# A mixture-of-experts decoder layer: the weight subtractions of a tile spread over three places, the rounding of w2 ahead of the eviction, a later owners' list

## What was changed

Three things are reordered. (1) VectorE subtracts w1 at the head of a routed tile, w3 after it has formed the gated product and the next tile's remainder, and w2 at the end as before; the one semaphore of the "up" weights becomes two, TensorE waits for w3's just before its product with w3, and the registers of the next tile are loaded on VectorE right behind w3's place (for the first tile, ahead of the last shared half's turn). (2) ScalarE rounds w2 ahead of the eviction of the tile before, after the same wait for `s_dn`. (3) The last steps of the owners' list leave stage 9 for stage 10, where the fill of table 0 was; that fill goes to the next half, beside fill 1; one step of the list, the doubled count, is dropped.

```diff
@@ -462,8 +462,8 @@
         turn = se("turn", [P, E])
         live = se("live", [P, 3])
         total_f = se("total_f", [P, 1])
-        who_f = se("who_f", [P, 3 * E])
-        who_i = se("who_i", [1, 3 * E], I32)
+        who_f = se("who_f", [P, 2 * E])
+        who_i = se("who_i", [1, 2 * E], I32)
 
 
         stW = ctx.enter_context(ExitStack())
@@ -495,7 +495,7 @@
         s_ys = [sem("s_ys0"), sem("s_ys1")]
         s_gat = [sem(f"s_gat{i}") for i in range(3)]
         s_cc = sem("s_cc")
-        NLOW, NPLACE = 47, 53
+        NLOW, NPLACE = 42, 48
         assert NT % FG == 0
 
         s_tx = sem("s_tx")
@@ -512,7 +512,8 @@
         s_dn = sem("s_dn")
 
         s_whi = sem("s_whi")
-        s_wlo = sem("s_wlo")
+        s_w1lo = sem("s_w1lo")
+        s_w3lo = sem("s_w3lo")
         s_w2lo = sem("s_w2lo")
         s_zero = sem("s_zero")
         s_sca = sem("s_sca")
@@ -535,7 +536,7 @@
         assert MERGED % 2 == 0 and MERGED < (B - 1) * ST
         FILLS = {}
         for i_ in range(NT):
-            at_ = (0, 1, 2, 2, 3, 3, 4, 4, 5, 5, 6, 6, 7, 7, 8, 8)[i_]
+            at_ = (1, 1, 2, 2, 3, 3, 4, 4, 5, 5, 6, 6, 7, 7, 8, 8)[i_]
             FILLS.setdefault((MERGED + 2 + at_ // 2, at_ % 2), []).append(i_)
 
         def shared(eng, half, between=None):
@@ -632,8 +633,8 @@
                     sp.wait_ge(s_who, 1)
                 e = sp.value_load(who_i[0:1, q:q + 1], min_val=0, max_val=E - 1)
                 downs = sp.value_load(who_i[0:1, E + q:E + q + 1], min_val=1, max_val=E + SH)
-                ups = sp.value_load(who_i[0:1, 2 * E + q:2 * E + q + 1], min_val=2, max_val=2 * (E + SH))
-                sp.wait_ge(s_wlo, ups)
+                sp.wait_ge(s_w1lo, downs)
+                sp.wait_ge(s_w3lo, downs)
                 sp.wait_ge(s_wup, 32 * (q + SH))
                 apart(sp)
                 weights(sp, s_wup, [(w1_r[:, par], w1_v[:, bass.ds(e, 1)]), (w3_r[:, par], w3_v[:, bass.ds(e, 1)])])
@@ -940,15 +941,14 @@
                 if not is_last(j, RT):
                     high_x(j + (NT + 1), 1 - par)
                 after = tile_facts(act, j + 1) if j + 1 < RT else None
+
+                act.wait_ge(s_dn, j + NH)
+                if_first(act, facts, split, DOWN)
                 if not is_first(j):
                     evacuate(j - 1, 1 - par)
-                if is_first(j):
-                    act.wait_ge(s_dn, NH)
-                if_first(act, facts, split, DOWN)
                 return after
 
             def evacuate(j, par):
-                act.wait_ge(s_dn, j + (NH + 1))
                 if j >= 2:
 
                     act.wait_ge(s_sca, 16 * (j - 1))
@@ -1060,8 +1060,10 @@
                 pe.wait_ge(s_gat[place(j)], 16 * (j // 3) + 16)
                 transposed(place(j))
 
-            def up(par, buf):
+            def up(par, buf, both=None):
                 for t, w in ((psUA, w1_s), (psUB, w3_s)):
+                    if both is not None and w is w3_s:
+                        pe.wait_ge(s_w3lo, both)
                     for c in range(C):
                         for n, (a_, b_) in enumerate(SPLIT):
                             mm = pe.matmul(t[:, 0:F], xgT[:, par, a_, c * P:(c + 1) * P], w[:, buf, b_, c, :],
@@ -1097,7 +1099,8 @@
                     if s == 0:
                         pe.wait_ge(s_xe, n + 1)
                     if n == 0:
-                        pe.wait_ge(s_wlo, 2 * (s + 1))
+                        pe.wait_ge(s_w1lo, s + 1)
+                        pe.wait_ge(s_w3lo, s + 1)
 
                     if not (is_first(n) and s == 0):
                         pe.wait_ge(s_hm, SH * n + s)
@@ -1144,9 +1147,9 @@
 
                 before, regs = state
 
-                pe.wait_ge(s_wlo, regs[0] * 2)
+                pe.wait_ge(s_w1lo, regs[0])
                 pe.wait_ge(s_xe, j + (NT + 1))
-                up(par, bass.ds(regs[1], 1))
+                up(par, bass.ds(regs[1], 1), regs[0])
                 after = registers(j + 1) if j + 1 < RT else None
                 if not is_last(j, RT):
                     gathered(j + 1)
@@ -1342,7 +1345,7 @@
                     raw, hi, lo = parts(buf)[n]
                     dve.wait_ge(s_whi, e * 3 + (n + 1))
                     apart(dve)
-                    dve.tensor_tensor(lo, raw, hi.bitcast(F32), ALU.subtract).then_inc(s_wlo if n in UP else s_w2lo, 1)
+                    dve.tensor_tensor(lo, raw, hi.bitcast(F32), ALU.subtract).then_inc((s_w1lo, s_w3lo, s_w2lo)[n], 1)
 
             def totals():
 
@@ -1383,11 +1386,14 @@
                 link(dve.tensor_copy(turn[:, :], bysize[:, :]))
 
                 link(dve.tensor_tensor(same, outer(turn[:, :]), inner(turn[:, :]), ALU.is_gt))
+
+            def owner_list():
+
+                inner, outer, same, more = ordered()
                 link(dve.tensor_tensor(more, inner(turn[:, :]), jrow[:, 0:E, :].to_broadcast([P, E, E]), ALU.is_equal))
                 link(dve.tensor_tensor(more, more, inner(jrow[:, 0:E, 0]), ALU.mult))
                 link(dve.tensor_reduce(who_f[:, 0:E], more, AX.X, ALU.add))
                 link(dve.tensor_scalar(who_f[:, E:2 * E], jrow[:, 0:E, 0], 1.0, live[:, 2:3], ALU.add, ALU.min))
-                link(dve.tensor_scalar(who_f[:, 2 * E:3 * E], who_f[:, E:2 * E], 2.0, None, ALU.mult))
                 dve.tensor_copy(who_i[:, :], who_f[0:1, :]).then_inc(s_who, 1)
 
             def places():
@@ -1496,9 +1502,8 @@
                 for stage in {(MERGED, 1): [totals], (MERGED + 1, 0): [sizes], (MERGED + 1, 1): [places, matches],
                               (MERGED + 2, 0): [slots], (NT - 2, 1): [sources], (NT - 1, 0): [owners]}.get((n, s), []):
                     stage()
-                if (n, s) != (MERGED + 2, 0):
-                    for m in FILLS.get((n, s), []):
-                        filled(m)
+                for m in FILLS.get((n, s), []):
+                    filled(m)
 
             def behind_gate(n, s):
                 if (n, s) == (MERGED + 1, 0):
@@ -1506,9 +1511,11 @@
                 elif (n, s) == (MERGED + 1, 1):
                     matched()
                 elif (n, s) == (MERGED + 2, 0):
-                    filled(0)
+                    owner_list()
                 elif (n, s) == (NT - 1, 0):
                     firsts()
+
+            first_facts = []
 
             def low_x(n, par):
                 dve.wait_ge(s_xhi, n + 1)
@@ -1551,17 +1558,20 @@
                     low_x(n + 1, 1 - par)
                 if s == 0 and not is_first(n):
                     summed(n - 1, 1 - par)
+                if is_last(n, NT) and s == SH - 1:
+                    first_facts.append(tile_facts(dve, 0))
                 turned(SH * n + s)
                 if is_last(n, NT) and s == SH - 1:
                     split(SH, 0, DOWN)
 
             def one(j, par, facts):
-                if_first(dve, facts, split, UP)
+                if_first(dve, facts, split, UP[0:1])
                 weighted(j)
                 if not is_last(j, RT):
                     low_x(j + (NT + 1), 1 - par)
                 if is_first(j):
                     summed(NT - 1, 1 - par)
+                if_first(dve, facts, split, UP[1:2])
                 after = tile_facts(dve, j + 1) if j + 1 < RT else None
                 turned(j + NH)
                 if_first(dve, facts, split, DOWN)
@@ -1822,7 +1832,7 @@
 
 
             shared(dve, half, between)
-            tiles(dve, one, tile_facts(dve, 0))
+            tiles(dve, one, first_facts[0])
 
             cc = [0]
```

## The computation

```python
x = layernorm(x + attn(x)); x = layernorm(x + xattn(x, fside, ctx))   # [2048, 512]
...
DIM, INTER, E, TOPK, N_SHARED = 512, 352, 16, 4, 2
scores = sigmoid(xf @ gate_w.T)          # top 4 of 16 experts, from 2 of 4 groups, with expert_bias
...
h = silu(einsum('td,edh->teh', xf, w1)) * einsum('td,edh->teh', xf, w3)
y = einsum('teh,ehd,te->td', h, w2, cw)  # cw: normalised weights of the chosen experts
z = silu(xf @ sw1) * (xf @ sw3) @ sw2    # two shared experts, side by side
out = layernorm(x + y + z)
```

## Where the time went without the edit

| | before |
|---|---|
| time, median of 3 runs | 1420.31 us (1411.0 to 1420.84) |
| profiled execution: its own time | 1418.7 us |
| its span | 1417.0 us |
| TensorE (matmul) busy | 1302.9 us, 92% |
| VectorE busy | 859.7 us, 61% |
| ScalarE busy | 428.9 us, 30% |
| granted TensorE clock, mean | 0.959 of full speed |
| share of TensorE in the chain that ended last | 69% |

### One profiled run, no edit

The page is one execution under the profiler, slowest core; times in us unless marked ns, Lnnn a source line. Parts: engine busy times, 40 slices in busy tenths (PEclk is TensorE's granted clock), DMA queues, the critical chain, the costliest instruction groups (busy, mean ns, idle before and its releaser), DMA issues.

```text
span 1417.0 us, 23908 instructions
## 1 busy us (share of the span) xinstructions
PE 1302.9 (92%) x7287; PEld 971.0 (69%) x7295; DVE 859.7 (61%) x1458; ACT 428.9 (30%) x639; POOL 394.2 (28%) x492
## 2 busy tenths in 40 slices
PE   7998898978999899979999899999999999999991
PEld 3554455534554455458888788899999999898991
DVE  2443687578776877698757887434443344647434
ACT  1123134411442243523220012223232233535323
POOL 1022002400151003300010492343444344443442
PEclk9898999999999999989999999999999999999996
DMA  8351334206222434420010140644654455669647
GB/s 288 93 142 46 121 88 138 89 5 203 75 75 74 130 79 120 160 68 31 31 60 30 45 153 31 198 78 80 144 137 78 83 141 137 182 165 292 133 95 261
DMA packets 89218, 162.22 MB, mean 114 GB/s; under 512 B 8480, under 2 KB 29472, under 8 KB 89072
## 3 DMA queue, kind: packets, MB, share of 16 engines
q1 hardware_dynamic: 72640, 121.83, 27.7%
q0 software_dynamic: 16448, 38.81, 14.2%
HBM read 112.11 MB, written 48.50 MB: 113 GB/s over the span
## 4 chain that ended last, share of the span: by engine, by line
PE 69%; DVE 13%; issue 7%; DMA 6%; ACT 3%; POOL 1%; SPq 0%; DVEq 0%; ACTq 0%; POOLq 0%
PE psR L1167 12%; PE psUA L1067 12%; PE psUB L1067 11%; PE psY L1074 8%; DMA sx_d<-yg,dst_i 4%; PE psR L1074 4%; PE psOT L1288 4%; PE psR L1257 4%; PE psST L1271 3%; PE psTX L1050 2%; PE psTH L1083 2%; PE psR L1181 2%; DVE nm L1718 1%; PE psR L1259 1%; DVE xs L1634 1%
## 5 line engine op out<-in xcount | busy, mean ns | idle before, releaser
L1067 PE MATMUL psUA<-w_s,xgT 128*128 (+1 forms) x1260 | 234.8, 336 | 9.4 <-DVE xgT L1515 5.1
L1067 PE MATMUL psUB<-w_s,xgT 128*128 (+1 forms) x1260 | 220.7, 324 | 0.0
L1067 PEld LDWEIGHTS psUA<-w_s,xgT 128*128 128x128 f32 x1260 | 205.8, 192 | 15.6 <-issue 5.4
L1067 PEld LDWEIGHTS psUB<-w_s,xgT 128*128 128x128 f32 x1260 | 207.0, 190 | 0.0
L874 POOL DMA_INDIRECT sx_d<-yg,dst_i x72 | 115.9, 1609 | 268.8 <-ACT yg L957 205.3
L919 ACT ACTIVATE silg<-psUA 128x352 f32<-128x352 f32 x105 | 48.7, 464 | 399.0 <-PE psUB L1067 399.0
L1074 PE MATMUL psY<-w_s,hgT 128*128 (+3 forms) x612 | 159.1, 403 | 0.0
L835 POOL TENSOR_SCALAR_AFFINE_SELECT pT<-pT 128x128 f32<-128x128 f32 (+1 forms) x192 | 61.5, 337 | 307.2 <-ACT pT L997 306.9
L1524 DVE SCALAR_TENSOR_TENSOR hg<-silg,cws,psUB 128x352 f32<-128x352 f32 x73 | 42.4, 580 | 170.3 <-ACT silg L919 170.3
L1718 DVE TENSOR_REDUCE nm<-psR 128x1 f32<-128x128 f32 (+3 forms) x256 | 113.4, 486 | 44.7 <-PE psR L1259 40.8
L1074 PEld LDWEIGHTS psY<-w_s,hgT 128*128 128x128 f32 (+1 forms) x612 | 110.5, 188 | 22.1
(11 more groups left out here) (246 smaller groups left out, 1920.6 us busy)
## 6 DMA issues: line engine op xcount, KB each, us to landing
room<-in_L_ffn_w_dram SPq DMA_DIRECT2D x32, 704.0 KB, 6.1
scr_d<-qhl SPq DMA_DIRECT2D x32, 512.0 KB, 3.8
qst<-scr_d SPq DMA_DIRECT2D x48, 256.0 KB, 4.0
kst<-scr_d SPq DMA_DIRECT2D x48, 256.0 KB, 6.0
room<-in_L_ffn_w_dram SPq DMA_DIRECT2D x16, 512.0 KB, 6.3
xt<-in_x_dram SPq DMA_DIRECT2D x4, 1024.0 KB, 7.6
xr<-in_x_dram SPq DMA_DIRECT2D x4, 1024.0 KB, 5.2
breg<-in_fside_BxS2xS_dram SPq DMA_DIRECT2D x4, 1024.0 KB, 8.3
```

The costliest lines, as they stand in the source:

```text
L1067: mm = pe.matmul(t[:, 0:F], xgT[:, par, a_, c * P:(c + 1) * P], w[:, buf, b_, c, :], start=(c == 0 and n == 0), stop=(c == C - 1 and n == ...
```

## Measured

Run time went down by 0.68%.

| | before | after |
|---|---|---|
| median | 1419.76 us (20 runs, 1411.0 to 1425.74) | 1409.71 us (20 runs, 1405.63 to 1415.36) |
| ratio | | 0.9932, 95% interval 0.9918 to 0.9946 |
| profiled execution, span | 1417.0 us | 1403.9 us |

The change makes the kernel about 10 us faster. So the stages are compared one by one.

The account below looks back on a forecast made before the run. TensorE was taken to set the pace, its waits for VectorE capping the gain at 11.7 us. Terms 3 (hg) + 1 (xgT) + 2 (list) - 1 (joined fill) = 5 us, from 1420.3 to 1415 us, range 1405 to 1424.

Parts of the forecast that it names:

- the owners' list in stage 9: Stage 9, chain that ended last: five steps of about 0.43 us, near 2.2 us, leave; 2 us gained.
- the joined fills: Half a tile after the list's new place: one fill joins another, some 2.2 us more VectorE work; 1 us given back.
- the prediction's ceiling: From 740 us to the end: TensorE's waits for VectorE, 11.7 us or 0.8%, cap any gain from reordering VectorE.
- the dropped step: Owners' list: one of the five steps of about 0.43 us leaving stage 9 vanishes; no separate gain given.
- the waits for hg: Experts' first routed tiles: waits caused by the subtraction go, those from ScalarE late behind slow scatters stay; 3 us gained.
- xgT: Routed part: shorter waits for xgT, the earlier loading of the first registers included; 1 us gained.
- The rounding of w2 ahead of the eviction: Routed tiles: eviction delayed by about 1.5 us, but the product buffer is double; counted as nothing.
- The rival of the prediction: Small experts: later reloads collide with evictions at six or seven, 2 us each, ending at 1435 us; slower by over 1%: 0.05.

## Afterwards

### Why the direction and the range were right, and the sum too small

The prediction was a gain of 5 us (1415 us, between 1405 and 1424); the kernel went from 1419.76 to 1409.71 us, ratio 0.9932. The direction and the range held, but two of its terms were mis-sized and a third cause wasn't in it. That the time lay in the range was luck in part: the clock behind TensorE's waits and the place of the weights, which brought about half of the gain by the profiles, were in no term.

**The main cause: the owners' list in stage 9.** The prediction gave the list's move from stage 9 to stage 10 2 us of gain, and took 1 us back for the table fill of VectorE that moved with it. In the profiles the stretch from the gate of shared tile 9's second half to that of tile 12's first took 43.78 us before, 39.17 after, and 39.43 with the list's move alone: 4.35 us, the largest single part of the result. Two more profiles with the list at its old place took 42.7 us, so its worth is 3.3 to 4.6 us; by the times alone, 1415.39 against 1417.57 us, it isn't clear of the spread. The prediction priced the list by VectorE's own time, the steps that leave stage 9 (2.0 us in the trace); this is the mis-sized term, as VectorE's lateness cost TensorE more than that. TensorE waited 1.20 and 1.31 us, and behind these waits its granted clock fell from 2.4 to 1.2 GHz (0.53 of full speed on the mean over 785 to 792 us), and the next two products took 3.89 and 3.07 us instead of 2.18 and 2.08. With the same late VectorE and the two waits filled with short products, the clock stayed at full speed, the products took 2.19 and 2.08 us, and the stretch 41.16 us. So 1.6 to 2.6 us of the list's worth were the clock and 1.7 us was waiting. The Trainium skill (TensorE: Matmul & The Clock Gate, What's actually happening) says that the array's clock is set by how busy the array has lately been; these runs agree: 0.53 with the two waits idle, 1.00 with them filled. The 1 us given back by the joined fills came, as a new wait for hg in the second half of shared tile 10 (timeline of the kernel after):

```profile
792.88 0.55 PE L1085 MATMUL psTH<-ident,hg 128*128 128x128 f32 x3 [1.01 <-DVE hg L1527]
```

But it was paid for in the first half, where a wait of TensorE for VectorE's first table went (waits of the kernel before; the kernel after has none of this line):

```profile
PE psR L1125 <- DVE breg L1442: 1.1, 1, 1.1
```

So the two halves of shared tile 10 took 8.21 + 7.41 us before and 6.27 + 9.27 after, the same in sum.

For the same reason the prediction's ceiling was wrong. It took 11.7 us, read as all that TensorE waited for VectorE after 740 us, as the most that reordering VectorE could bring. The wait of 1.1 us just shown is missing in that sum, which makes it 12.8 us, and the clock behind a wait isn't in it at all. The gain of 10 us stayed under the ceiling, yet TensorE's waits for VectorE fell only from 12.8 to 8.3 us, with 2.5 us of waiting for a gather new.

**The cause that was missed: the place of the split weights.** The dropped count made two small buffers shorter, and the split weights w1, w3 and w2 behind them moved; nothing else that a routed tile's products read lies behind them. A routed tile that waits for nothing went from 6.73 to 6.69 us. With the lists back at their old length and everything else as after, it took 6.73 us and the ratio was 0.9975; with the kernel before and only this move, it took 6.69 us and the ratio was 0.9987 (0.9967 to 1.0007), so by its time this move alone isn't clear of the spread. Over 47 tiles the two pairs differ by 1.8 and 2.0 us; about 3 us over the 73 tiles is an estimate from that. The prediction counted the dropped step only as one less for VectorE, where it takes 0.17 us, and didn't ask what lies behind the buffer. Why this place is better for TensorE no run shows.

**The subtractions: right in mechanism, but given back for the most part.** The prediction took 3 us from the waits for hg and 1 us from xgT, by letting w3's subtraction wait until hg and xgT are formed. With the routed tiles alone changed the waits for hg fell from 5.0 to 2.4 us and those for xgT from 5.1 to 4.5, tiles 16, 24 and 40 lost their extra 0.25 us each, and tiles 49 to 53 fell from 29.60 to 28.24 us. But that kernel, with the subtractions, the registers and w2's rounding changed and the list and the buffers left, timed at 0.9990 (0.9969 to 1.0011). TensorE has a new wait in the second routed tile: it comes to the turn of the third tile's input earlier, and the gather of that input isn't there. The prediction asked which results of VectorE come earlier, and not what TensorE needs next; that is the step that failed here. The chain of work after, and that of the kernel with only the list moved:

```profile
878.98 0.69 DVE yg L1548
...
880.43 5.41 DMA xg<-x_d,src_i
```

```profile
890.16 0.56 DVE yg L1544
...
891.48 3.43 DMA xg<-x_d,src_i
```

In both the gather starts behind the last sum of the shared tiles, but it takes 5.41 us after the change and 3.43 without the new places. Of these 2.0 us, 0.85 lie in GpSimd's issue of the gather, 1.80 us instead of 0.95, while w3's subtraction runs beside it (the last section shows that this goes together). The other 1.1 us lie behind the issue and stay open: loads of weights are issued from 0.4 us ahead of that issue's end after the change, and from 0.9 us behind it with only the list moved, but no run changed that.

Here too the wait brought the clock down. TensorE after the change, and with only the list moved:

```profile
885.89 1.01 PE L1050 MATMUL psTX<-ident,xg 128*128 128x128 f32 x4 [2.46 <-DMA xg<-x_d,src_i]
886.55 3.66 PE L1076 MATMUL psY<-w_s,hgT 128*128 x9
```

```profile
894.95 0.66 PE L1050 MATMUL psTX<-ident,xg 128*128 128x128 f32 x4 [0.39 <-DMA xg<-x_d,src_i]
895.36 2.35 PE L1074 MATMUL psY<-w_s,hgT 128*128 x9
```

The window of the kernel after has a granted clock of 0.66:

```profile
885.00:890.00 5.00, 4.11 (x13) 3.41 (x14) 1.15 (x2) 0.58 (x1) 0.78 (x1) 0.66 1.06 385
```

From the gate of the last shared half to that of routed tile 1 the time fell from 19.62 to 16.52 us, and from routed tile 1 to 2 it rose from 6.73 to 10.95. Three other profiles with the old places took 18.1 to 18.2 and 7.3 to 7.4 us there, so against them the new places gained 1.6 us and lost 3.6.

**The rounding of w2 ahead of the eviction** was counted as nothing, and that held: with it put back behind the eviction the ratio was 0.9932 again, 1408.89 us (six runs, 0.9910 to 0.9955).

The rival of the prediction, later loads and evictions that collide at the small experts and end at 1435 us, isn't borne out: the stretch where scatters are slow took 38.25 us before and 39.82 after, and between 37.2 and 40.6 in six other profiles with and without the new order.

### What to carry to other kernels

A wait of TensorE costs more than its length where the clock falls behind it: look at the granted clock and at the durations of the next products, not only at the waits. When a step is dropped or a buffer shortened, compare the undisturbed tile as well as the disturbed one; here a change in the place of operands was worth some 3 us by the estimate above, more than the reordering of the subtractions that was the point, with 1.6 us by its time, not clear of the spread. And before counting a wait as gone, ask what TensorE will wait for next (here a gather).

### What wasn't expected of the hardware

TensorE's products depended on where the split weights lie: 6.73 or 6.69 us per tile, with the same instructions. The Trainium skill (SBUF — State Buffer, Who interferes with whom) says that TensorE never waits for another engine at SBUF's ports; no run here shows whether the difference has to do with other engines.

GpSimd's issue of a gather takes up to about twice as long while VectorE subtracts weights (timeline of GpSimd, kernel after; subtractions run from 879.78 to 881.41 and from 979.75 to 981.38 us):

```profile
880.43 1.80 POOL L862 DMA_INDIRECT xg<-x_d,src_i  x1 [13.49 <-DVE yg L1548]
...
973.45 0.99 POOL L862 DMA_INDIRECT xg<-x_d,src_i  x1 [0.30 <-issue]
...
980.13 2.10 POOL L862 DMA_INDIRECT xg<-x_d,src_i  x1 [0.30 <-issue]
```

It holds for the whole profile of the kernel after. Ten of its 76 gathers start while a subtraction of weights runs, and each ends 0.82 to 0.86 us behind the end of that subtraction; five start ahead of a subtraction that they meet, and take 0.94 to 0.99 us as if it weren't there; the other 61 take 0.98 to 1.23. Scatters do the same: ten of 72 start inside a subtraction and end 1.46 to 1.47 us behind it, up to 3.16 us long, and the others take 1.58 to 1.62. So an issue that meets a running subtraction lasts until that one has ended, and most of its own work comes behind. For the gather that TensorE waited for that makes 0.85 of its 2.0 us more; no run took the subtraction away there alone. The Trainium skill (SBUF — State Buffer, Who interferes with whom) says that a VectorE instruction with two SBUF inputs, as this subtraction is, contends with a GpSimd instruction that reads SBUF. The 1.80 and 2.10 us against 0.99 agree with that, if the gather reads its row numbers src_i, which lie in SBUF, as it is issued.
